# Six rearrangements in the first third of an eight-core macaron kernel, and two passes of its recurrence moved between engines

### What is the reference?

```python
def _weight_quant(w):
    scale = 1.0 / jnp.clip(jnp.mean(jnp.abs(w)), 1e-05)
    wq = jnp.clip(jnp.round(w * scale), -1.0, 1.0) / scale
def _L0_ffn_ref(x, w_gate, w_up, w_down):        # inner width 4096
    gate = silu(_bitlinear(x, w_gate)); up = _bitlinear(x, w_up)
    return _bitlinear(gate * up, w_down)
def step(carry, kv_t):                           # wkv, one row of time
    p, q, o = carry
    no2 = jnp.maximum(w_exp + o, k_t)
    A2 = jnp.exp(w_exp + o - no2); B2 = jnp.exp(k_t - no2)
    return ((A2 * p + B2 * v_t, A2 * q + B2, no2), out)
x = x + 0.5 * _L0_ffn_ref(_layernorm(x), w_gate, w_up, w_down)
x = x + _L0_attn_ref(_layernorm(x), ...)         # sr * wkv(w, u, k, v), then Wo
x = x + 0.5 * _L0_ffn_ref(_layernorm(x), w_gate, w_up, w_down)
```

### What does the change do?

- `root(("n", 0))` moves from behind all 16 attention casts to behind cast 11; the normalized rows of tile 0 are written into `lrp[1]` instead of a buffer that lies under the cast buffers, and two of the cast buffers move.
- A third fp8 buffer is added (`NDIR` 7 to 8) and the slots of the ternary chunks are dealt anew. The stores of the ternary chunks 0 to 6 are issued behind the load of chunk 15.
- The rows of tile 1 are turned by TensorE and ScalarE at the start, into a buffer of their own, in place of four DMA transposes at the end of `gu` of tile 0.
- The absolute sum of chunk 14 goes from VectorE to ScalarE.
- `A0` 4 to 5: five of the eight column blocks of `gu` of tile 1 run ahead of `down` of tile 0, instead of four.
- In the recurrence the pass `o_prev + wneg - o_cur` goes from VectorE to GpSimd as a subtraction, with `wneg` added as the bias of the exponential, which becomes two instructions; the product `bv` goes from VectorE to GpSimd. In tiles 1 and 2 the slots are spread wider over `gu`, and those from 7 (tile 1) or 8 (tile 2) run behind it.

```diff
...
-    A0 = 4
+    A0 = 5
-    NDIR = 7
+    NDIR = 8
-    IN_SLOT = (4, 5, 6, 0, 1, 2, 3, 4, 5, 6, 0, 1, 2, 5, 6, 0, 5, 6, 5, 6, 5, 6, 5, 6)
+    IN_SLOT = (4, 5, 6, 0, 1, 2, 3, 7, 4, 5, 6, 0, 1, 2, 4, 5, 6, 5, 7, 6, 5, 7, 6, 5)
...
-    SLOT_FIRST = {0: 0, 1: 2, 2: 5, 3: 8, 4: 11, 5: 14, 6: 17, 7: 20, 8: 23, 9: 26}
+    NWITH = (7, 8)
+    SLOT_FIRST = {0: 0, 1: 2, 2: 6, 3: 10, 4: 14, 5: 18, 6: 22, 7: 25, 8: 28, 9: 31}
...
-        atb = [None] * 4
-        atf[0], atf[1], atb[0], atb[1] = over(
+        atf[0], atf[1] = over(
-            ("atb0", [P, UB // 2], BF16), ("atb1", [P, UB // 2], BF16))
+)
+        _, xqT1 = over(("chunk_6", [P, UB], F32), ("xqT1", [P, NCT, TT], F16))
...
-        *chS, junk, junk_half = over(
-            *[(f"chS{i}", [P, UB], F32) for i in range(6)],
-            ("junk", [P, UB], F16), ("junk_half", [P, UB // 2], F16))
+        *chS, junk = over(
+            *[(f"chS{i}", [P, UB], F32) for i in range(6)], ("junk", [P, UB], F16))
+        _, junk_half = over(("chunks_q8s", [P, 6 * UB + 3 * UB // 4], F32), ("junk_half", [P, UB // 2], F16))
-        q8 = [q8a, q8b]
+        _, q8c = over(("chunks_q8", [P, 6 * UB + UB // 2], F32), ("q8c", [P, UB], F8))
+        q8 = [q8a, q8b, q8c]
...
-        atf[2], atf[3], atb[2], atb[3] = over(
+        atf[2], atf[3], *atb = over(
-            ("atb2", [P, UB // 2], BF16), ("atb3", [P, UB // 2], BF16))
+            *[(f"atb{i}", [P, UB // 2], BF16) for i in range(4)])
...
+        def xn_of(t, sub):
+            return ap2(lrp[1], sub * C, C) if t == 0 else xn[sub][:]
...
-                s = (n - ND0 + 1) % NW0
+                s = (3, 0, 1, 2, 4)[(n - ND0) % NW0]
...
-                    e.dma_start_transpose(ap3(xnT, 16 + sub * P, NCT, XW, P), xn[sub][:]
+                    e.dma_start_transpose(ap3(xnT, 16 + sub * P, NCT, XW, P), xn_of(t, sub)
...
-                    e.wait_ge(pe.sem, pe.val(("u", 0, 0, NST - 4)))
-                    turn_xq(0, 1, 0, xqB)
-                    e.wait_ge(pe.sem, pe.val(("u", 0, 0, NST - 3)))
-                    turn_xq(0, 1, 1, xqB)
-                    e.wait_ge(pe.sem, pe.val(("u", 0, 0, NST - 2)))
-                    turn_xq(0, 1, 2, xqB)
-                    turn_xq(0, 1, 3, xqB)
...
-            e.wait_ge(pe.sem, pe.val(("turned", NSUB - 1)))
+            e.wait_ge(pe.sem, pe.val(("turned", 0, NSUB - 1)))
-            after_tern = {1: (11,), 2: (12,), 4: (13,), 5: (14,), 6: (15,), 10: (16, 22), 11: (23,),
+            after_tern = {1: (11,), 2: (12,), 4: (13,), 5: (14,), 10: (16, 22), 11: (23,),
+            late = []
-                e.dma_start(scr_f[m, :, :], ternary_out(m)[:]).then_inc(stored(m).tick(m, 16), 16)
+                late.append(m)
+                if m == 6 or m > 6:
+                    after_tern_stores = late
+                    late = []
+                else:
+                    after_tern_stores = []
+                if m == 6:
+                    chunk(15)
+                for w in after_tern_stores:
+                    e.dma_start(scr_f[w, :, :], ternary_out(w)[:]).then_inc(stored(w).tick(w, 16), 16)
...
-                for sub in range(NSUB):
-                    e.wait_ge(xqT_in[sub].sem, xqT_in[sub].val((0, 1)))
+                    if a == 0:
+                        e.wait_ge(ac.sem, ac.val(("tern", 23)))
+                    if a in (2, 3):
+                        e.wait_ge(stored(DOWN_ORDER[-1]).sem, stored(DOWN_ORDER[-1]).val(DOWN_ORDER[-1]))
+                        e.wait_ge(stored(DOWN_ORDER[-2]).sem, stored(DOWN_ORDER[-2]).val(DOWN_ORDER[-2]))
-                        e.wait_ge(ac.sem, ac.val(("tern", 23)))
+                    if a == 11:
+                        root(("n", 0))
+                                ).then_inc(po.tick(), 1)
+                e.tensor_tensor(ap2(eb[b], 0, TT), ap2(ob, 0, TT), ap2(ob, 1, TT), ALU.subtract
+            def wkv_bv(t, ct):
+                b = ct % 2
+                e.wait_ge(ac.sem, ac.val(("ex", t, ct)))
+                if t == NT - 1:
+                    e.wait_ge(ac.sem, ac.val(("kvr", t, 1, ct)))
+                if ct:
+                    e.wait_ge(dv.sem, dv.val(("P", t, ct - 1)))
+                e.tensor_tensor(bv[:], ap2(eb[b], TT, TT), ap2(v_sb, ct * TT, TT), ALU.mult
+                                ).then_inc(po.tick(("bv", t, ct)), 1)
...
+                    wkv_bv(t, ct)
...
-            root(("n", 0))
...
-            def turned(sub):
-                e.wait_ge(pe.sem, pe.val(("turned", sub)))
-                e.activation(ap3(xqT, sub * P, NCT, TT, P), ap3(psA, sub * 1024, NCT, P, P), ACT.Copy
-                             ).then_inc(ac.tick(("turned", sub)), 1)
+            def turned(t, to):
+                for sub in range(NSUB):
+                    e.wait_ge(pe.sem, pe.val(("turned", t, sub if t == 0 else NSUB - 1)))
+                    e.activation(ap3(to, sub * P, NCT, TT, P), ap3(psA, sub * 1024, NCT, P, P), ACT.Copy
+                                 ).then_inc(ac.tick(("turned", t, sub)), 1)
...
-                    e.activation(ap2(eb[b], 0, 2 * TT), ap2(eb[b], 0, 2 * TT), ACT.Exp
+                    e.activation(ap2(eb[b], 0, TT), ap2(eb[b], 0, TT), ACT.Exp,
+                                 bias=wneg[:, i:i + 1]).then_inc(ac.tick(), 1)
+                    e.activation(ap2(eb[b], TT, TT), ap2(eb[b], TT, TT), ACT.Exp
...
-            for sub in range(NSUB):
-                turned(sub)
+            turned(0, xqT)
+            turned(1, xqT1)
...
-            abs_sum(15, 0)
+            abs_sum(14, 0)
+            abs_sum(14, 1)
+            abs_sum(15, 0)
...
-            gu(1, 0, wkv_side(1, SLOT_FIRST, 0, NCT + 1))
+            gu(1, 0, wkv_side(1, SLOT_FIRST, 0, NWITH[0]))
+            for i in range(NWITH[0], NCT + 1):
+                wkv_slot(1, i)
-            gu(1, 1, wkv_side(2, SLOT_FIRST, 0, NCT + 1))
+            gu(1, 1, wkv_side(2, SLOT_FIRST, 0, NWITH[1]))
+            for i in range(NWITH[1], NCT + 1):
+                wkv_slot(2, i)
...
-                    e.tensor_scalar(xn[sub][:], xs_of(sub), mv[:, sub, 0:1],
+                    e.tensor_scalar(xn_of(t, sub), xs_of(sub), mv[:, sub, 0:1],
...
-                e.scalar_tensor_tensor(ap2(eb[b], 0, TT), o_prev, wneg[:, ct:ct + 1], o_cur,
-                                       ALU.add, ALU.subtract).then_inc(dv.tick(), 1)
...
-                e.tensor_tensor(bv[:], e1, v_ct, ALU.mult).then_inc(dv.tick(), 1)
+                e.wait_ge(po.sem, po.val(("bv", t, ct)))
...
-            for m in (9, 11, 12, 13, 14):
+            for m in (9, 11, 12, 13):
...
-            gu(1, 0, wkv_paced(1, SLOT_FIRST, 3), 1)
+            gu(1, 0, wkv_paced(1, {i: SLOT_FIRST[i] for i in range(NWITH[0])}, 2), 1)
+            for _ in wkv(1, NWITH[0], NSLOT):
+                pass
...
-            gu(1, 1, wkv_paced(2, SLOT_FIRST, 3), 1)
+            gu(1, 1, wkv_paced(2, {i: SLOT_FIRST[i] for i in range(NWITH[1])}, 2), 1)
+            for _ in wkv(2, NWITH[1], NSLOT):
+                pass
...
-            def product(b, sub, s):
+            def product(b, sub, s, xT=xqT):
-                    mm = e.matmul(psum(b, IW), ap2(xqT, ct * TT + sub * P, P),
+                    mm = e.matmul(psum(b, IW), ap2(xT, ct * TT + sub * P, P),
-            def turn_first():
+            def turn_first(t, src):
-                    e.wait_ge(dv.sem, dv.val(("xq", 0, 0, sub)))
+                    bank(2 * sub)
+                    e.wait_ge(dv.sem, dv.val(("xq", 0, t, sub)))
-                        mm = e.matmul(ap2(psA, sub * 1024 + ct * P, P), ap2(xqA[sub], ct * P, P), ident[:],
+                        mm = e.matmul(ap2(psA, sub * 1024 + ct * P, P), ap2(src[sub], ct * P, P), ident[:],
-                    mm.then_inc(pe.tick(("turned", sub)), 1)
-                    ac_out[2 * sub] = ac_out[2 * sub + 1] = ac.val(("turned", sub))
+                    mm.then_inc(pe.tick(("turned", t, sub)), 1)
+                    ac_out[2 * sub] = ac_out[2 * sub + 1] = ac.val(("turned", t, sub))
...
-                            e.wait_ge(ac.sem, ac.val(("turned", sub)))
+                            e.wait_ge(ac.sem, ac.val(("turned", 0, sub)))
...
-                        if iw == 0:
+                        if iw == 0 and (f, t) == (0, 1):
+                            e.wait_ge(ac.sem, ac.val(("turned", 1, sub)))
+                        elif iw == 0:
-                            product(b + j, sub, s).then_inc(pe.tick((nm_, f, t, n)), 1)
+                            product(b + j, sub, s, xqT1 if (f, t) == (0, 1) else xqT).then_inc(pe.tick((nm_, f, t, n)), 1)
...
-            turn_first()
+            turn_first(0, xqA)
+            turn_first(1, xqB)
```

### What does the profiler show before the change?

The page is one execution under the profiler, slowest core; times in us unless marked ns, Lnnn a source line. Parts: engine busy times, 40 slices in busy tenths (PEclk is TensorE's granted clock), DMA queues, the critical chain, the costliest instruction groups (busy, mean ns, idle before and its releaser), DMA issues.

```text
span 3385.3 us, 42452 instructions; the slowest of 8 cores (3371.9 to 3385.3 us)
## 1 busy us (share of the span) xinstructions
PE 3142.3 (93%) x14374; PEld 1410.9 (42%) x14374; DVE 2173.7 (64%) x3117; ACT 1055.2 (31%) x1232; POOL 645.2 (19%) x583
## 2 busy tenths in 40 slices
PE   1777789989999799999999999999999999999998
PEld 0332334434444344444444444444444444444443
DVE  7764186779637944557773767566774677658643
ACT  3754023526205501023521235023430235035110
POOL 0000403405203500001410034000420034014200
PEclk9889899999999999999999999999999999999999
DMA  9698974382385263747365643747356463663533
GB/s 313 226 273 259 334 204 149 84 246 70 77 270 151 77 166 108 197 138 199 124 164 147 169 136 128 203 126 183 128 150 186 129 177 129 165 196 109 132 110 81
DMA packets 473507, 559.59 MB, mean 165 GB/s; under 512 B 371664, under 2 KB 371664, under 8 KB 467920
## 3 DMA queue, kind: packets, MB, share of 16 engines
q1 hardware_dynamic: 467248, 523.32, 54.0%
q0 software_dynamic: 4608, 25.17, 2.3%
q10 hardware_dynamic: 1440, 8.39, 0.7%
HBM read 396.38 MB, written 69.21 MB: 138 GB/s over the span
## 4 chain that ended last, share of the span: by engine, by line
PE 76%; DVE 8%; DMA 6%; issue 4%; ACT 3%; POOL 2%; SPq 0%; DVEq 0%; another core or an unknown queue 0%; ACTq 0%; POOLq 0%
PE psA L1432 41%; PE psA L1498 23%; PE psA L1531 10%; DMA atf<-Watt 3%; PE psA L1545 2%; DMA chS<-Wffn 2%; DVE hbuf L1203 1%; DVE hbuf L1183 1%; ACT ring L743 1%; DVE qb L1116 1%; ACT q8a L743 1%; DVE hm L1215 0%; ACT q8b L743 0%; DVE st L952 0%; DVE bv L1111 0%
## 5 line engine op out<-in xcount | busy, mean ns | idle before, releaser
L1432 PE MATMUL psA<-ring,xqT 128*128 128x512 fp8e4 x8000 | 1752.3, 382 | 91.4 <-DVE hbuf L1203 63.0
L1432 PEld LDWEIGHTS psA<-ring,xqT 128*128 128x128 f16 x8000 | 784.8, 98 | 1054.1 <-issue 127.3
L1498 PE MATMUL psA<-ring,hqT 128*128 128x512 fp8e4 x4096 | 898.2, 382 | 39.2 <-DVE hs L1181 18.8
L767 ACT ACTIVATE gate<-psA,gsc 128x512 f32<-128x512 f32 x496 | 332.9, 686 | 1453.2 <-PE psA L1432 1265.4
L1203 DVE SCALAR_TENSOR_TENSOR hbuf<-psA,usc,gate 128x512 f16<-128x512 f32 x496 | 367.5, 745 | 408.4 <-PE psA L1432 309.1
L1498 PEld LDWEIGHTS psA<-ring,hqT 128*128 128x128 f16 x4096 | 402.0, 98 | 533.7 <-issue 58.6
L1531 PE MATMUL psA<-lrp,ring 128*128 128x512 bf16 x1536 | 332.8, 379 | 0.0
L616 POOL TENSOR_SCALAR ve<-mv 128x4 f32<-128x4 f32 x24 | 17.0, 708 | 1470.8 <-DVE mv L958 1470.7
L1231 DVE SCALAR_TENSOR_TENSOR xs<-psA,dsc,xs 128x1024 f32<-128x1024 f32 x60 | 76.1, 1281 | 319.7 <-DMA xs<-x 177.8
L1209 DVE TENSOR_REDUCE hm<-hbuf 128x1 f32<-128x1024 f16 x192 | 234.1, 1219 | 20.5 <-DVE hbuf L1203 0.9
L1531 PEld LDWEIGHTS psA<-lrp,ring 128*128 128x128 bf16 x1536 | 150.3, 98 | 181.2
(11 more groups left out here) (138 smaller groups left out, 2198.2 us busy)
## 6 DMA issues: line engine op xcount, KB each, us to landing
ring<-scr_f SPq DMA_DIRECT2D x368, 512.0 KB, 4.5
ring<-scr_a SPq DMA_DIRECT2D x128, 512.0 KB, 4.7
chS<-Wffn SPq DMA_DIRECT2D x19, 2048.0 KB, 25.6
xs<-x SPq DMA_DIRECT2D x15, 2048.0 KB, 9.2
scr_x<-xs SPq DMA_DIRECT2D x14, 2048.0 KB, 11.0
xs<-scr_x SPq DMA_DIRECT2D x13, 2048.0 KB, 9.2
atf<-Watt POOLq DMA_DIRECT2D x16, 1024.0 KB, 22.8
out<-xs SPq DMA_DIRECT2D x7, 2048.0 KB, 10.2
```

Of the source, the lines that this page charges most:

```text
L767: e.activation(gate_of(f, t, n), psum(gate_bank(f, t, n), IW), ACT.Silu, scale=sc[:, sub:sub + 1]).then_inc(ac.tick(("gate", f, t, n)), 1)
L1432: mm = e.matmul(psum(b, IW), ap2(xqT, ct * TT + sub * P, P), bass.AP(ring8[s], ct * IW, [[UB, P], [1, IW]]), start=(ct == 0), stop=(ct == ...
L1498: mm = e.matmul(psum(2 * sub + cw, 512), ap2(hqT, (k * NJ + j) * TT + sub * P, P), bass.AP(ring8[s], j * C + cw * 512, [[UB, P], [1, 512]] ...
```

### What were the times without the change?

| what | before |
|---|---|
| median of 3 runs | 3391.52 us (3389.49 to 3461.66) |
| profiled execution, its time | 3386.87 us |
| span of its slowest core | 3385.3 us |
| TensorE matmul busy | 3142.3 us, 93% |
| VectorE busy | 2173.7 us, 64% |
| ScalarE busy | 1055.2 us, 31% |
| GpSimd busy | 645.2 us, 19% |
| mean granted TensorE clock, cores | 0.973 to 0.981 |

### What was predicted before the run?

The prediction took TensorE, busy for 93% of the span, to set the time, with nearly all idle time in the first third. It summed 27 + 9 + 9 + 6 + 13 - 8 = 56 us, from 3391.5 to 3336 us, between 3296 and 3374.

### Faster or slower?

Slower: a run takes 2.5% more time than it did.

| what | before | after |
|---|---|---|
| median | 3391.73 us (4 runs) | 3475.39 us (4 runs) |
| ratio, 95% interval | | 1.0246 (1.0223 to 1.0269) |
| span of the profiled execution | 3385.3 us | 3472.9 us |
| TensorE matmul busy | 3142.3 us | 3168.7 us |
| VectorE busy | 2173.7 us | 2115.0 us |

The kernel became 2.5% slower.

The account below looks back on a forecast made before the run.

Parts of the forecast that it names:

- the two passes given to GpSimd: Recurrence loop: two passes like GpSimd's 1.53 us one slow slots by about 2 us each; 8 us charged over later tiles and end.
- a longer loop would hold TensorE up in each tile: Bank releases after down held up some 15 us in each of six tiles, about 3425 us; slower by over 2%: 0.03.
- The early root: Tile 0: GpSimd's root behind cast 11 comes some 30 us earlier, TensorE runs four outputs ahead; gain about 27 us.
- The stores behind the load of chunk 15: First third: with six stores behind that load, its sum ends earlier; 9 of a 12.6 us wait gained.
- The turns on TensorE: Tile 1: the 13.6 us wait for DMA turns goes, but VectorE's last quantizations hold the same banks; gain 9 us.
- Five blocks ahead of `down`: Before down of tile 0: one more block gives down weights time to land; 6 of 17.2 us of waits gained.
- The recurrence between outputs: Other 31.9 us of hbuf waits: VectorE loses a 1.50 us pass and a product per slot, slots spread wider; gain 13 us.

### Why was the prediction wrong?

It forecast 3336 us; the kernel took 3475.4 us, against 3391.7 before.

**The main cause, and the step that failed.** The prediction said that the two passes given to GpSimd would slow a slot of the recurrence by about 2 us and cost 8 us in all. They cost 130 us: with both back on VectorE the kernel took 3345.6 us. Nearly all of that is the place of one of them. The changed kernel with nothing altered but the place of the product `bv` in GpSimd's order, behind the five passes of the previous slot instead of ahead of them, took 3346.7 us, 129 us less. The mechanism is a wait inside an engine's own order. `bv` needs ScalarE's exponentials and sigmoid of its slot, which in turn need GpSimd's subtractions just ahead. Put right behind them, it made GpSimd stand 6.09 us in each slot, with the passes that VectorE waited for queued behind it. A slot (128 channels of the recurrence) went from 12.74 to 18.63 us; with `bv` moved back in the order it took 13.16 us. The prediction added durations of passes and never followed where GpSimd would stop.

**The work itself cost nothing.** With `bv` back on VectorE and the subtraction left on GpSimd the kernel took 3346.0 us, with both back 3345.6, with both on GpSimd in the better order 3346.7. These differ by less than the executions of one kernel do. So sharing the work out brought nothing either: VectorE lost busy time that no one waited for.

**Why it reached the end.** The prediction saw that VectorE had only 2.23 us to spare before the outputs of the second `down`, and rated as unlikely that a longer loop would hold TensorE up in each tile. That is what happened. In each of the four tiles from 1350 to 3000 us TensorE waited about 6.2 us (24.9 in all) for those outputs, and behind one of these waits its granted clock averaged 0.86 for 4 us more. The loss can be laid out by TensorE's matmuls, at 0.216 us each (1645.3 us for 7621 of them, from 1350 to 3000 us before); this is an estimate, as other cores of these executions differ by up to some 60 matmuls in the first 1350 us. With `bv` ahead of the previous slot TensorE did 5021 matmuls in the first 1350 us, and 5318 with `bv` behind it: 297 fewer, or 64 us. From 1350 to 3000 us it did 7449 against 7629, or 39 us, about 10 a tile. After 3000 us its waits were 38.1 us against 17.5. These make 124 of the 129 us. The prediction priced this case at 3425 us, with 15 us in each of six tiles and nothing for the first third: too much for a tile, too little in all.

**The gains, taken one by one.** The prediction forecast 64 us for the rest of the change. Without the bad order it was worth 41 to 43 us. That it would come in the first third was right: with `bv` in the better order TensorE did 5318 matmuls in the first 1350 us against 5093 before, of which 32 are the added turns; the other 193 are about 42 us.
- The early root, 27 us: wrong. With the root put back behind all casts the kernel took 3345.0 to 3349.0 us, against 3342.8 to 3349.5 with the early one. The wait went from GpSimd's root to the DMA transposes of the same rows, for which VectorE then stood 24.6 us. They were issued while the attention weights kept the DMA engines full (a share of 1.00 from 380 to 400 us) and landed after a median 16.4 us instead of 3.2. The Trainium skill, Trainium Kernel Development and Optimization, Key Constraints, says that DMAs issued from different queues run on the same 16 engines and interleave. The trace agrees: the transposes came from SyncE, and of the 9.57 MB that moved from 396 to 432 us GpSimd's queue had 6.08.
- The stores behind the load of chunk 15, 9 us: about right by the trace, though not tried by itself and not apart from the sum of chunk 14, which went to ScalarE. TensorE's wait for the sum that chunk 15 completes fell from 12.6 to 2.4 us, and the first gated output of `gu` came 9.8 us earlier (at 138.4 instead of 148.2 us).
- The turns on TensorE, 9 us: too much by the trace. The 13.6 us wait for the DMA turns went, but others stood in its place, 22.5 us in all from 200 to 250 us against 19.6 before: for the gated outputs of `gu` (`hbuf`), for a sum of weights (`acc`) and for a ternary chunk (`scr_f`). This part wasn't tried by itself either. The changed kernel there (total us, times, longest us):

```profile
PE psA L1467 <- DVE hbuf L1234: 11.1, 4, 6.8
PE psA L1439 <- DVE acc L943: 6.6, 1, 6.6
PE psA L1467 <- DMA ring<-scr_f: 4.4, 1, 4.4
```

- Five blocks ahead of `down`, 6 us: near it by the trace. The waits there for the down weights fell from 17.2 to 2.4 us. With the root behind all casts, as before, TensorE's waits for down weights and `hbuf` from 300 to 560 us came to 40.3 us, against 49.0 before. This part wasn't tried by itself.
- The recurrence between outputs, 13 us: the mechanism was another. Fewer passes on VectorE brought nothing; the wider spread of the slots, with the last ones behind `gu`, did. With the old spread and `bv` in the better order the kernel took 3365.7 us instead of 3346.7, so it is worth 19 us.

### What carries over to other kernels?

Before a pass is moved to another engine, write down that engine's program order and mark for each instruction whose result it waits for. An instruction that waits for a chain which this same engine has just started belongs behind all work that is already free to run. When a wait is taken away, look at what stands right behind it on the same path: a root that came 26 us earlier was worth a few microseconds at most, because the transposes behind it met full DMA engines.

### What did the runs show of the hardware that was not expected?

A stall of 6.4 us on TensorE cost more than its length: the granted clock averaged 0.64 over the 8 us that held most of it and 0.86 over the 4 us after it, and then was 1.00 again. In these 12 us 25 matmuls took 7.35 busy us, where 25 at 0.216 us take 5.4, so the clock added an estimated 2 us to the stall.

Four DMA transposes issued beside GpSimd's loads and stores of the attention weights landed after a median 16.4 us (10.2 to 27.6), and after a median 3.2 us in the kernel that issued them behind these loads.

VectorE's scan of 128x512 f32 took 2.14 us beside a working GpSimd and 1.28 us beside an idle one. Even so, 152 us more of work on GpSimd (796.8 us busy with `bv` in the better place against 644.7 with both passes back) changed the time of the kernel by about 1 us, less than its executions differ among themselves.
